# A gated cross-attention block on one core: TensorE's hand-written order dealt anew, an 8-bit ending, and a small VectorE pair moved to GpSimd

## The chip, the core and the metric

One Trainium2 chip, one of its cores. The metric is the device time of one execution in microseconds (us), the median of the runs shown. Before the change: 680.97 (three runs, 680.14 to 683.22).

## What is computed

x is 2048 x 256, the context 1601 x 192. A cross-attention of 16 heads of 16 is added to x, then a feed-forward layer whose activations and weights are rounded to 8-bit steps. Cut to what matters:

```python
def xattn(x, context):                       # x is layernormed
    q, k, v = x @ Wq.T + bq, context @ Wk.T + bk, context @ Wv.T + bv
    attn = softmax(einsum('ihd,jhd->hij', q, k) / 4)
    return einsum('hij,jhd->ihd', attn, v).reshape(2048, 256) @ Wo.T + bo

def fake_quant(x, clip):                     # one scale for the whole tensor
    scale = sigmoid(clip) * max(abs(x)) / 127
    return clip(round(x / scale), -128, 127) * scale

def ffn(x):                                  # 256 -> 704 -> 256, weights rounded by rows
    xq = fake_quant(x, clip_x)
    h = fake_quant(silu(xq @ Wg.T) * (xq @ Wu.T), clip_down)
    return h @ Wd.T

x = x + tanh(g_xattn) * xattn(layernorm(x), ctx)
x = x + tanh(g_ffn) * ffn(layernorm(x))
```

## The kernel before

The program writes each engine's instructions and all semaphores by hand. It has three stages.

**Start.** K, Q and V are computed. Q and K are split into two parts each (terms with a rounded and a rest part), laid out so that one matmul over 64 rows gives a head's scores for 128 keys.

**Attention groups.** There are 4 blocks of 512 queries (NB) and 4 groups of 4 heads (NG), so 16 groups, numbered n. A group has three kinds of TensorE work, on the same engine in a fixed order:

- *scores*: 52 tiles (13 key tiles of 128 by 4 heads), `score_tile` (line 919), each 128 keys x 512 queries into one of three banks of PSUM (`score_bank`). ScalarE makes the exponential of each (line 741) into `probs`. A tile may overwrite its bank when the exponential three tiles back is done.
- *maxima*: the maximum of the scores over all keys has to be known ahead of a group, so scores are computed once more in another layout for the group that comes next or after it: 26 chunks of two halves (`max_half`, line 897), reduced by VectorE from PSUM (lines 1201 and 1204; 24 wide chunks, 2 narrow ones) in a ring of two (MXR).
- *products*: probabilities times V, `product` (line 930), in 52 quarters (13 key tiles x 4 quarters of the queries), accumulated in bank SCR.

The list `ORDER` says how they are dealt: each entry (a visit) holds a section of pairs (scores, maxima halves) and then a number of product quarters. Scores run 8 tiles ahead of the group (AHEAD), so the last tiles scored in a group belong to the next one. Score tiles and halves lie on rows 0 to 63 or 64 to 127, alternately. In group 14 only the first `WHOLE` entries are used, then the remaining key tiles one by one; group 15 has no maxima and goes key tile by key tile, with extra matmuls of the output projection and of weight transpositions between (EXTRA).

When a group's products are done, ScalarE copies the sum bank to `U` (`output_out`, line 732) at its place in ScalarE's queue, ahead of exponential number 8 of the next group. The next group's first product waits for it. SyncE sends the sums of U through memory, VectorE inverts them (line 1226), SyncE spreads the reciprocals to R (lines 504, 508), GpSimd multiplies U by R (`output`, line 631).

The negative maxima of group n + 1 are turned by VectorE in the middle of group n (`turn_maxima`, lines 1209 and 1212) and split into a rounded part and a rest (`part_maxima`, lines 1218 and 1220). SyncE (`shift`, lines 450 and 453) then writes both parts into the shift rows of QS, with two steps of transfers and a wait at the end; in its queue this stands behind the reciprocals of group n - 1. In every second group the transfers of line 515 follow at once. TensorE's first score of group n + 1 waits for `shift_in`.

**End.** The last group's U is copied by ScalarE, then transposed, inverted and multiplied by VectorE (lines 1363 to 1371), while TensorE runs projection matmuls (984). x is normalised a second time; the largest absolute value goes over all partitions. Rounding x uses the addition of a large constant (MAGIC): scale and add in float32 (`round_x` on VectorE, line 1407, and line 782 on ScalarE), subtract and cap above (1415), cap below (1416). TensorE transposes the four blocks (`turn_x`, line 1070), the first right after warming matmuls (`keep_warm`, line 868), the others between the first gate/up tiles; ScalarE (776) and VectorE (1428) copy two each. 24 gate/up tiles follow (line 1093) through four pairs of banks: ScalarE makes silu (793) and for two tiles in three also scales the other half (795), GpSimd multiplies (647) or VectorE does both (1438), VectorE takes absolute maxima (1445). After warming matmuls around one small matmul (1098) the 16 down products (1107) follow, in four blocks of four. Each block's `hid` is rounded by the same MAGIC passes, dealt to ScalarE (799, 803), GpSimd (653) and VectorE (1459, 1467, 1468, 1480). VectorE scales the products (1486), GpSimd or VectorE adds x (656, 1489), SyncE stores.

Of the kernel before, what the change touches and what calls it, by code (L numbers as in the profile page):

```python
# [25 lines left out]
I32 = mybir.dt.int32  # L26
F32R = mybir.dt.float32r
# [135 lines left out]
def build(nc, x, ctxT, WqT, WkT, WvT, WoP, bq, bk, bv, bo, wg, wu, wd, g_x, g_f, clip_x, clip_d, out):  # L163
    with ExitStack() as ctx:
# [44 lines left out]
        magic = sb("magic", [P, 1])  # L209
        unmagic = sb("unmagic", [P, 1])  # L210
# [23 lines left out]
        xqT = probs[:].rearrange("p a b n -> p (a b n)").bitcast(BF16)[:, TOK * D:2 * TOK * D].rearrange("p (a n) -> p a n", a=HALVES)  # L234
        qs = QSf[:, :]
# [108 lines left out]
        LENT, LOWERED = 3, 4  # L344
# [4 lines left out]
        direct = lambda k: k + 1 - pooled(k)  # L349

# [196 lines left out]
        def _(pool):  # L547
# [55 lines left out]
            for e in PARTED[HOST + 2:]:  # L603
                if e == ("q", 0, 2):
                    const(10, pool.tensor_copy(identb[:, :], ident[:, :]))
                    pool.memset(R[:, :], 1.0)
                    pool.memset(magic[:, :], MAGIC)
                    const(11, pool.memset(unmagic[:, :], QMAX + 1 - MAGIC))
# [51 lines left out]
        def _(act):  # L660
# [102 lines left out]
            output_out(NB - 1, NG - 1)  # L763
# [15 lines left out]
            for n in (1, 3):  # L779
                if n == 3:  # L780
                    act.wait_ge(xn2_ready, 2)
                act.activation(xn2(n), xn2(n), ACT.Identity, scale=col(INVX), bias=magic[:, 0:1]).then_inc(f_u, 1)
            for n in range(2):
                turned_x(n)
# [753 lines left out]
```

## Time and profile before

| | us |
|---|---|
| median of three runs | 680.97 |
| profiled execution | 679.81 |
| its span, first to last instruction | 678.0 |
| TensorE busy | 642.7 (95%) |
| VectorE busy | 596.7 (88%) |
| ScalarE busy | 527.0 (78%) |
| GpSimd busy | 114.3 (17%) |
| exponentials, line 741, 832 of them | 436.9 |
| wide maxima, line 1201, 384 of them | 450.3 |

Busy times of matmuls overlap and their ends are modelled, so a busy TensorE isn't one at its peak. Engines are named in rows as PE (TensorE, with PEld its weight loads), DVE (VectorE), ACT (ScalarE), POOL (GpSimd) and SPq (SyncE's DMA issues). In brackets stands how long the engine was idle ahead of the instruction, and what released it.

### The profile page before, as it was taken

What the parts mean: (1) busy time and instruction counts of PE and PEld (TensorE: products, weight loads), DVE (VectorE), ACT (ScalarE), POOL (GpSimd) and SP (SyncE); (2) the same over time, 40 slices, a digit from 0 to 9 for tenths busy, and PEclk for the clock granted to TensorE, in tenths of its full rate; (3) what the DMA queues carried; (4) which work ended last, traced back from release to release, by engine and by line L of the source; (5) the groups of instructions that cost most, each with busy time, mean ns of one, the idle gap of its engine ahead of it and who ended that gap; (6) DMA issues with size and microseconds to landing.
All of it is one profiled execution on the core that took longest, in us unless ns stands there. A gap on an engine that the chain in (4) does not pass through costs nothing.

```text
span 678.0 us, 13956 instructions
## 1 busy us (share of the span) xinstructions
PE 642.7 (95%) x5601; PEld 313.5 (46%) x5604; DVE 596.7 (88%) x755; ACT 527.0 (78%) x982; POOL 114.3 (17%) x117
## 2 busy tenths in 40 slices
PE   8888999999999999999999999999999999998986
PEld 6534443534353434343444444444444444457473
DVE  6797799989899999999999999999999985678886
ACT  3256788888887879787988898988888887765965
POOL 4615703100000000000000000000000003201845
PEclk9999999999999999999999999999999999999999
DMA  8666600200100010000000010101000001000003
GB/s 213 180 208 198 221 2 27 54 27 12 34 13 26 13 32 13 26 19 27 22 16 19 27 30 9 43 5 33 10 11 9 6 11 53 10 1 1 0 1 125
DMA packets 26995, 30.33 MB, mean 45 GB/s; under 512 B 12001, under 2 KB 18658, under 8 KB 26930
## 3 DMA queue, kind: packets, MB, share of 16 engines
q1 hardware_dynamic: 25330, 26.55, 13.7%
q0 software_dynamic: 560, 2.16, 1.0%
q8 instruction: 44, 0.72, 0.5%
q10 hardware_dynamic: 1040, 0.72, 0.4%
q14 instruction: 21, 0.17, 0.1%
HBM read 17.32 MB, written 7.93 MB: 37 GB/s over the span
## 4 chain that ended last, share of the span: by engine, by line
PE 75%; ACT 12%; DVE 9%; issue 2%; DMA 1%; ACTq 0%; DVEq 0%
PE PS L930 30%; PE PS L919 21%; PE PS L897 15%; ACT probs L741 6%; DVE mx L1201 4%; PE PS L995 2%; PE PS L857 2%; PE PS L868 2%; ACT KSf L799 1%; ACT V L793 1%; ACT big L803 1%; ACT U L732 1%; DMA probs<-in_WkT 1%; ACT V L795 1%; PE PS L824 1%
## 5 line engine op out<-in xcount | busy, mean ns | idle before, releaser
L741 ACT ACTIVATE probs<-PS 128x512 f32<-128x512 f32 (+1 forms) x832 | 436.9, 601 | 85.1 <-PE PS L919 73.9
L1201 DVE TENSOR_REDUCE mx<-PS 128x2 f32<-128x1024 f32 x384 | 450.3, 1218 | 40.5 <-PE PS L897 37.7
L930 PE MATMUL PS<-probs,V 128*32 128x128 f32 (+4 forms) x3048 | 240.6, 408 | 13.7 <-ACT U L732 13.2
L897 PE MATMUL PS<-KS,QS 64*128 64x512 f32 (+1 forms) x1024 | 238.3, 402 | 8.1 <-DVE mx L1201 7.3
L919 PE MATMUL PS<-QS,KS 64*128 64x512 f32 (+1 forms) x832 | 244.3, 437 | 0.8 <-ACT probs L725 0.8
L919 PEld LDWEIGHTS PS<-QS,KS 64*128 64x128 f32 (+1 forms) x832 | 111.0, 180 | 110.5 <-ACT probs L741 95.1
L897 PEld LDWEIGHTS PS<-KS,QS 64*128 64x128 f32 x1024 | 114.4, 185 | 72.1 <-DVE mx L1201 43.6
L930 PEld LDWEIGHTS PS<-probs,V 128*32 128x32 f32 (+1 forms) x3048 | 67.0, 108 | 120.2 <-issue 60.1
L631 POOL TENSOR_TENSOR big<-U,R 128x512 f32<-128x512 f32 x15 | 19.3, 1285 | 427.0 <-DMA R<-r_scr 427.0
L868 PE MATMUL PS<-ident 128*128 128x128 f32 x214 | 27.2, 291 | 1.8 <-POOL ident L554 1.8
L868 PEld LDWEIGHTS PS<-ident 128*128 128x128 f32 x214 | 26.8, 207 | 2.6 <-POOL ident L554 1.8
L1204 DVE TENSOR_REDUCE mx<-PS 128x8 f32<-128x528 f32 x32 | 22.7, 708 | 2.6 <-PE PS L897 0.7
L1093 PE MATMUL PS<-probs,QSf 128*128 128x512 bf16 (+1 forms) x93 | 21.8, 380 | 2.3 <-ACT probs L776 1.3
L647 POOL TENSOR_TENSOR KSf<-V 128x512 f32<-128x512 f32 x15 | 18.8, 1270 | 11.9 <-ACT V L795 11.9
L1275 DVE SCALAR_TENSOR_TENSOR x_sb<-PS,scal,x_sb 128x512 f32<-128x512 f32 x8 | 6.0, 751 | 15.9 <-PE PS L995 14.6
L565 POOL TENSOR_TENSOR probs<-probs 128x512 f32<-128x512 f32 (+2 forms) x11 | 13.0, 1183 | 35.5 <-ACT probs L725 35.4
L1107 PE MATMUL PS<-QSf,big 128*128 128x256 bf16 x96 | 14.0, 275 | 3.1 <-DVE big L1468 1.9
L793 ACT ACTIVATE V<-PS,winv 128x512 f32<-128x512 f32 (+1 forms) x24 | 16.2, 719 | 0.5 <-PE PS L1093 0.5
L857 PE MATMUL PS<-big,probs 128*128 128x512 f32 x32 | 15.6, 611 | 0.8 <-ACT big L701 0.8
L1093 PEld LDWEIGHTS PS<-probs,QSf 128*128 128x128 bf16 (+1 forms) x96 | 8.7, 99 | 14.3 <-issue 3.1
L1445 DVE TENSOR_REDUCE hmx<-KSf 128x1 f32<-128x512 f32 (+1 forms) x24 | 15.0, 672 | 0.0
L596 POOL TENSOR_SCALAR xn<-xn,winv 128x256 f32<-128x256 f32 (+1 forms) x14 | 7.2, 533 | 45.6 <-DVE winv L1191 45.6
(156 smaller groups left out, 365.1 us busy)
## 6 DMA issues: line engine op xcount, KB each, us to landing
QS<-q_scr SPq DMA_DIRECT2D x42, 128.0 KB
q_scr<-probs SPq DMA_DIRECT2D x7, 512.0 KB, 3.2
KS<-k_scr SPq DMA_DIRECT2D x6, 400.2 KB, 4.6
out<-xn SPq DMA_DIRECT2D x16, 128.0 KB, 1.7
R<-r_scr SPq DMA_DIRECT2D x60, 32.0 KB, 1.8
x_sb<-in_x SPq DMA_DIRECT2D x3, 512.0 KB, 6.5
KS<-probs SPq DMA_DIRECT2D x12, 100.1 KB, 2.9
KS<-probs SPq DMA_DIRECT2D x12, 100.0 KB, 2.4
```

The costliest lines, as they stand in the source:

```text
L631: pool.tensor_tensor(dst, U[:, n % 2, :], R[:, :], ALU.mult).then_inc(u_free, 1)
L647: pool.tensor_tensor(hid[0:r, i, QB * n:QB * n + QB], silu[0:r, k % 4, :], upb[0:r, k % 4, :], ALU.mult).then_inc(h_pool, 1)
L741: act.activation(probs[0:r, (i // GH) % PRING, j, :], PS[0:r, score_bank(i), :], ACT.Exp, scale=SCALE).then_inc(exp_done, 1)
L793: act.activation(silu[0:r, k % 4, :], PS[0:r, 2 * (k % 4), :], ACT.Silu, scale=winv[0:r, 0, i:i + 1]).then_inc(silu_ready, 1)
L857: mm = pe.matmul(dst[:, :], wq_sb[:, a, P * m:P * m + P], xnT[:, a, QB * c:QB * c + QB], start=(a == 0), stop=(a == 1))
L868: pe.matmul(PS[:, bank, 0:P], ident[:, :], ident[:, :], start=True, stop=True)
L897: mm = pe.matmul(PS[:, bank, k * w:k * w + w], QR[r0:r0 + HALF, g, p, P * t:P * t + P], KR[r0:r0 + HALF, PAIRS * g + p, n0:n0 + w], start= ...
L919: pe.matmul(PS[0:r, score_bank(i), :], KR[r0:r0 + HALF, PAIRS * g + p, P * kt:P * kt + r], QR[r0:r0 + HALF, g, p, :], start=True, stop=Tru ...
L930: mm = pe.matmul(PS[32 * j:32 * j + 32, SCR, P * q0:P * q1], V[0:r, kt, GH * g + j, :], probs[0:r, (KT * n + kt) % PRING, j, P * q0:P * q1 ...
L1093: mm = pe.matmul(PS[0:r, 2 * (k % 4) + w, :], wT[:, w, a, P * i:P * i + r], xqT[:, a, QB * n:QB * n + QB], start=(a == 0), stop=(a == 1))
L1201: dve.tensor_reduce(top[:, p, :, t], PS[:, bank:bank + 2, :], AX.X, ALU.max).then_inc(mx_reduced, 1)
L1204: dve.tensor_reduce(top[:, p, :, :], src, AX.X, ALU.max).then_inc(mx_reduced, 1)
```

## The change

`ORDER` is replaced: 17 visits instead of 19, the first of which now begins with a section and not with a product. `part_maxima` goes from VectorE to GpSimd for every group but the first; there each call stands behind `output` of two groups earlier, so the parts of group n + 1 stand behind the multiplication of group n - 1. ScalarE no longer copies the last U; VectorE reads the bank. x and h are rounded by writing 8-bit integers in one instruction (`xi`, `hi`) and one copy that widens them to bfloat16 (`widen_x`, `widen_h`), where there were MAGIC passes and caps; the four gate/up tiles ahead of the ring use two pairs of banks (`gu_pair`), and the transpositions of x stand one by one between them. VectorE copies three of the four transposed blocks. GpSimd rounds part of all four blocks of h. The down products run over the rows of hid forwards and backwards in turn.

```diff
 ORDER = [
-    ([], 1),
-    ([(2, 2), (1, 0)], 3),
-    ([(0, 2), (3, 2)], 4),
-    ([(1, 1), (1, 1)], 1),
-    ([(1, 1), (1, 1)], 3),
-    ([(0, 2), (3, 2)], 5),
+    ([(2, 2), (1, 0)], 4),
+    ([(1, 2), (2, 1)], 3),
+    ([(0, 1), (2, 2), (1, 0)], 3),
+    ([(1, 2), (2, 0)], 3),
     ([(0, 2), (3, 2)], 3),
-    ([(2, 2), (1, 0)], 2),
-    ([(1, 2), (2, 2), (1, 0)], 1),
-    ([(0, 2), (2, 0)], 3),
-    ([(2, 2), (1, 1)], 3),
-    ([(0, 1), (2, 1), (1, 1)], 3),
+    ([(0, 2), (3, 0)], 3),
+    ([(0, 2), (2, 1), (1, 1)], 3),
+    ([(1, 2), (2, 2), (1, 2), (2, 0)], 3),
+    ([(1, 2), (2, 1)], 4),
+    ([(1, 1), (1, 1), (1, 1)], 3),
     ([(2, 2), (1, 0)], 3),
     ([(0, 2), (3, 2)], 3),
-    ([(1, 2), (2, 0)], 3),
-    ([(1, 1), (1, 2), (1, 0)], 3),
-    ([(1, 2), (2, 1)], 3),
-    ([(2, 2), (1, 0)], 3),
-    ([(1, 2), (2, 2)], 2),
+    ([(1, 1), (1, 1), (1, 0)], 2),
+    ([(0, 2), (2, 0)], 3),
+    ([(0, 2), (2, 1), (1, 1)], 3),
+    ([(1, 1), (1, 1), (1, 0)], 3),
+    ([(0, 2), (2, 2)], 3),
 ]
...
+        def gu_pair(k):
+            return k % 2 if k < 4 else (k - 2) % 4
...
+            def part_maxima(n):
+                pool.wait_ge(nm_ch, 3 * n + 2)
+                pool.wait_ge(m_out, 64 * n)
+                pool.tensor_scalar(nparts[:, 0, :].bitcast(F32R), nmT[:, :], 1.0, 0.0, ALU.mult, ALU.add).then_inc(nm_ch, 1)
+                pool.wait_ge(nm_ch, 3 * n + 3)
+                pool.tensor_tensor(nparts[:, 1, :], nmT[:, :], nparts[:, 0, :], ALU.subtract).then_inc(nparts_ready, 1)
+            part_maxima(1)
             round_weight(0)
...
                 output(n)
+                if n + 2 < NB * NG:
+                    part_maxima(n + 2)
...
-            for n in range(1, NB):
-                h = hid[:, LENT:IT - 1, QB * n:QB * n + QB]
-                pool.tensor_scalar(h, h, col(INVH), MAGIC, ALU.mult, ALU.add).then_inc(hp_ready, 1)
+            for n in range(NB):
+                i0 = LENT + 1 if n == 0 else LENT
+                pool.tensor_scalar(hi[:, i0:IT - 1, QB * n:QB * n + QB], hid[:, i0:IT - 1, QB * n:QB * n + QB], col(INVH), 0.0,
+                                   ALU.mult, ALU.add).then_inc(hp_ready, 1)
...
-            output_out(NB - 1, NG - 1)
...
             for n in range(NB):
-                i0, i1 = (OWN, IT - 1) if n == 0 else (0, LENT)
-                round_h(n, P, i0, i1)
+                round_h(n, P, *((OWN, LENT + 1) if n == 0 else (0, LENT)))
                 round_h(n, ILAST, IT - 1, IT)
-                if n:
-                    act.wait_ge(hu_ready, 2 * n + 2)
-                    lower_clip_h(n, P, 0, LENT)
-                    act.wait_ge(hp_ready, n)
-                    lower_clip_h(n, P, LENT, LOWERED)
-                    lower_clip_h(n, ILAST, IT - 1, IT)
...
-                if k == 1:
-                    turn_x(1)
-                    turn_x(2)
-                if k == 2:
-                    turn_x(3)
-                if k in (0, 2):
-                    pe.wait_ge(turned_act, 1 if k == 0 else 2)
-                if k == 2:
-                    pe.wait_ge(turned_dve, 2)
-                if k >= 4:
-                    tile_read(pe, k - 4)
+                if 1 <= k <= 3:
+                    turn_x(k)
+                if k == 0:
+                    pe.wait_ge(turned_act, 1)
+                if k == 4:
+                    pe.wait_ge(turned_dve, 3)
+                if gu_before(k) is not None:
+                    tile_read(pe, gu_before(k))
...
-                                (turn_maxima, part_maxima)[i](n + 1)
+                                if i == 0:
+                                    turn_maxima(n + 1)
...
-            dve.wait_ge(u_ready, n + 2)
-            dve.transpose(UT[:, :], U[:, n % 2, :]).then_inc(u_ch, 1)
+            dve.wait_ge(probs_free, KT * n + KT + PRING)
+            dve.transpose(UT[:, :], PS[:, SCR, :]).then_inc(u_ch, 1)
...
+                link(dve.tensor_scalar(xi[:, 4 * n:4 * n + 4, :], xn2(n), col(INVX), None, ALU.mult))
+            def widen_x(n):
...
+                dve.tensor_copy(xq[:, 4 * n:4 * n + 4, :], xi[:, 4 * n:4 * n + 4, :]).then_inc(f_xq, 1)
...
+            link(dve.tensor_scalar(hi[:, 0:OWN, 0:QB], hid[:, 0:OWN, 0:QB], col(INVH), None, ALU.mult))
+            widen_h(0, P, 0, OWN)
+            dve.wait_ge(hu_ready, 1)
+            widen_h(0, P, OWN, LENT + 1)
+            dve.wait_ge(hp_ready, 1)
+            widen_h(0, P, LENT + 1, IT - 1)
+            dve.wait_ge(hu_ready, 2)
+            widen_h(0, ILAST, IT - 1, IT)
```

## Rows read from the trace of the kernel before

**Rows 1.** Windows, one group: window, its length, busy time of each engine (with its instructions).

```profile
core 0: us, PE busy (x) PEld busy (x) DVE busy (x) ACT busy (x) POOL busy (x), PEclk, DMA share, GB/s
308.84:341.48 32.64, 31.77 (x320) 14.50 (x316) 30.26 (x32) 27.84 (x54) 1.28 (x1) 1.00 0.08 21
```

**Rows 2.** Timeline of ScalarE (start, length, instruction): first and fourteenth copy of U.

```profile
111.11 0.62 ACT L732 ACTIVATE U<-PS 128x512 f32<-128x512 f32 x1
...
539.39 0.62 ACT L732 ACTIVATE U<-PS 128x512 f32<-128x512 f32 x1
```

**Rows 3.** Timeline of TensorE in the group of rows 1.

```profile
309.79 0.42 PE L930 MATMUL PS<-probs,V 128*32 128x128 f32 x8 [0.87 <-ACT U L732]
310.14 0.49 PE L919 MATMUL PS<-QS,KS 64*128 64x512 f32 x2
...
311.03 0.85 PE L930 MATMUL PS<-probs,V 128*32 128x384 f32 x8
311.81 0.49 PE L897 MATMUL PS<-KS,QS 64*128 64x512 f32 x2
...
322.25 0.50 PE L919 MATMUL PS<-QS,KS 64*128 64x512 f32 x1
...
323.91 0.43 PE L930 MATMUL PS<-probs,V 128*32 128x128 f32 x8
...
336.70 0.64 PE L919 MATMUL PS<-QS,KS 64*128 64x512 f32 x2
...
339.78 0.49 PE L919 MATMUL PS<-QS,KS 64*128 64x512 f32 x1
...
340.91 0.64 PE L930 MATMUL PS<-probs,V 65*32 65x256 f32 x8
342.43 0.32 PE L930 MATMUL PS<-probs,V 128*32 128x128 f32 x4 [0.88 <-ACT U L732]
```

**Rows 4.** Timeline of VectorE: a subtraction, then reciprocal, cast and subtraction a group later.

```profile
294.34 1.16 DVE L1220 TENSOR_TENSOR nparts<-nmT,nparts 128x32 f32<-128x32 f32 x1
...
322.82 0.24 DVE L1226 RECIPROCAL rsum<-sums 128x16 f32<-128x16 f32 x1
...
327.63 0.17 DVE L1218 CAST nparts<-nmT 128x32 fp32r<-128x32 f32 x1
327.83 0.19 DVE L1220 TENSOR_TENSOR nparts<-nmT,nparts 128x32 f32<-128x32 f32 x1
```

**Rows 5.** Timeline of GpSimd: a 128x256 scaling, and the multiplication in both groups.

```profile
71.28 0.48 POOL L616 TENSOR_SCALAR bo_sb<-bo_sb,scal 128x256 f32<-128x256 f32 x1
...
294.17 1.29 POOL L631 TENSOR_TENSOR big<-U,R 128x512 f32<-128x512 f32 x1 [29.23 <-DMA R<-r_scr]
...
329.65 1.28 POOL L631 TENSOR_TENSOR big<-U,R 128x512 f32<-128x512 f32 x1 [34.20 <-DMA R<-r_scr]
```

**Rows 6.** Timeline of SyncE's queue: the transfers right behind the shift's last wait.

```profile
301.43 2.50 SPq L515 DMA_DIRECT2D big<-big  x4
```

**Rows 7.** Timeline of TensorE at the end.

```profile
609.73 9.99 PE L868 MATMUL PS<-ident 128*128 128x128 f32 x88
...
621.63 0.81 PE L1093 MATMUL PS<-probs,QSf 128*128 128x512 bf16 x3 [1.34 <-ACT probs L776]
...
651.31 5.52 PE L868 MATMUL PS<-ident 128*128 128x128 f32 x48
658.72 10.44 PE L1107 MATMUL PS<-QSf,big 128*128 128x256 bf16 x72 [1.89 <-DVE big L1468]
670.38 3.52 PE L1107 MATMUL PS<-QSf,big 128*128 128x256 bf16 x24 [1.22 <-DVE big L1480]
```

**Rows 8.** Timeline of ScalarE in gate/up: silu of the first tile and of tile 3.

```profile
623.85 0.68 ACT L793 ACTIVATE V<-PS,winv 128x512 f32<-128x512 f32 x1
...
627.45 0.69 ACT L793 ACTIVATE V<-PS,winv 128x512 f32<-128x512 f32 x1 [0.18 <-PE PS L1093]
```

**Rows 9.** Timeline of VectorE, first block of hid.

```profile
652.39 0.75 DVE L1459 TENSOR_SCALAR KSf<-KSf,scal 128x1024 f32<-128x1024 f32 x1
654.11 2.65 DVE L1467 TENSOR_SCALAR big<-KSf 128x2560 bf16<-128x2560 f32 x1 [0.96 <-ACT KSf L799]
```

More of the change, by code:

```diff
@@ L26 @@
 I32 = mybir.dt.int32
+I8 = mybir.dt.int8
 F32R = mybir.dt.float32r
@@ L342, in parts_of @@
             return k_parts[:, :, KCH[e[2]][0]:KCH[e[2]][0] + width(e)]
-        LENT, LOWERED = 3, 4
+        LENT = 3
         OWN = 2
@@ L349, in build, with gu_bank, gu_before @@
         direct = lambda k: k + 1 - pooled(k)
+        def gu_pair(k):
+            return k % 2 if k < 4 else (k - 2) % 4
+        def gu_bank(k):
+            return 2 * gu_pair(k)
+        def gu_before(k):
+            return max([q for q in range(k) if gu_pair(q) == gu_pair(k)], default=None)
         def tile_read(eng, k):
@@ L781, in _ @@
                     act.wait_ge(xn2_ready, 2)
-                act.activation(xn2(n), xn2(n), ACT.Identity, scale=col(INVX), bias=magic[:, 0:1]).then_inc(f_u, 1)
-            for n in range(2):
-                turned_x(n)
+                act.activation(xi[:, 4 * n:4 * n + 4, :], xn2(n), ACT.Identity, scale=col(INVX)).then_inc(f_u, 1)
+            turned_x(0)
             act.wait_ge(scales_ready, 1)
@@ L1101, in _ @@
             for t in range(TOK):
-                pe.wait_ge(hq_ready, 4 * (t // 4) + 2)
+                pe.wait_ge(hq_ready, 4 + 2 * (t // 4))
                 if t >= 6:
                     pe.wait_ge(y_tmp, t - 5)
-                for i in range(IT):
+                for k in range(IT):
+                    i = k if t % 2 == 0 else IT - 1 - k
                     r = irows(i)
-                    mm = pe.matmul(PS[:, t % 6, 0:D], hq[0:r, i, P * t:P * t + P], wdT[0:r, i, :], start=(i == 0), stop=(i == IT - 1))
+                    mm = pe.matmul(PS[:, t % 6, 0:D], hq[0:r, i, P * t:P * t + P], wdT[0:r, i, :], start=(k == 0), stop=(k == IT - 1))
                 mm.then_inc(d_mm, 1)
@@ L1370, in _ @@
             dve.wait_ge(odd_free, 2 * NB)
-            dve.tensor_tensor(OdT[:, 1, :], U[:, 1, :], R[:, :], ALU.mult).then_inc(u_free, 1)
+            dve.tensor_tensor(OdT[:, 1, :], PS[:, SCR, :], R[:, :], ALU.mult).then_inc(u_free, 1)
             dve.wait_ge(sig_ready, 1)
@@ L1405, in round_x @@
             def round_x(n):
-                chained[0] += 1
-                dve.tensor_scalar(xn2(n), xn2(n), col(INVX), MAGIC, ALU.mult, ALU.add).then_inc(stat_ch, 1)
-            def clip_x(n):
+                link(dve.tensor_scalar(xi[:, 4 * n:4 * n + 4, :], xn2(n), col(INVX), None, ALU.mult))
+            def widen_x(n):
                 if n % 2:
                     dve.wait_ge(f_u, n // 2 + 1)
-                else:
-                    dve.wait_ge(stat_ch, chained[0])
-                link(dve.tensor_scalar(xq[:, 4 * n:4 * n + 4, :], xn2(n), -MAGIC, QMAX, ALU.add, ALU.min))
-                dve.tensor_scalar(xq[:, 4 * n:4 * n + 4, :], xq[:, 4 * n:4 * n + 4, :], -QMAX - 1, None, ALU.max).then_inc(f_xq, 1)
+                dve.tensor_copy(xq[:, 4 * n:4 * n + 4, :], xi[:, 4 * n:4 * n + 4, :]).then_inc(f_xq, 1)
             round_x(0)
-            clip_x(0)
+            widen_x(0)
             dve.tensor_scalar(winv[:, 0:2, :], wsc[:, 0:2, :], col(SX), None, ALU.mult).then_inc(scales_ready, 1)
-            clip_x(1)
+            widen_x(1)
             round_x(2)
-            clip_x(2)
-            clip_x(3)
-            for n in range(2, 4):
+            widen_x(2)
+            widen_x(3)
+            for n in range(1, 4):
                 dve.wait_ge(tr_mm, n + 1)
@@ L1454, in _, with widen_h, widen_rows @@
             dve.sem_inc(sch_ready, 1)
[L1456 to L1480 removed]
+            def widen_h(n, r, i0, i1):
+                dve.tensor_copy(hq[0:r, i0:i1, QB * n:QB * n + QB], hi[0:r, i0:i1, QB * n:QB * n + QB]).then_inc(hq_ready, 1)
+            def widen_rows(n):
+                dve.wait_ge(hp_ready, n + 1)
+                dve.wait_ge(hu_ready, 2 * n + 1)
+                widen_h(n, P, 0, IT - 1)
+                dve.wait_ge(hu_ready, 2 * n + 2)
+                widen_h(n, ILAST, IT - 1, IT)
             def scaled(n):
@@ L1498, in _ @@
                 if n + 2 < NB:
-                    clip_h(n + 2)
+                    widen_rows(n + 2)
 def _wo_rows(wo):
```

54 lines of the change are left out of this document (13 added, 41 removed).

## The prediction

> **What bounds the kernel now.** I read the stretches of one group first, because sixteen groups (four blocks of queries by four groups of heads) make 85% of the span. In a group of 32.64 us TensorE is busy for 31.77, VectorE for 30.26, ScalarE for 27.84 [rows 1]. Three engines are nearly full and hand each other work through small rings, so what counts is not one engine's sum but where TensorE's written-out order makes it idle. The copies of U mark the groups' ends: from the first (111.11) to the fourteenth (539.39) there are 13 groups of 32.94 on average [rows 2], 0.3 more than the clean group of rows 1.
>
> TensorE's own row of time [rows 3] gives me the price list. A product of one quarter takes 0.35 (309.79 to 310.14), of three 0.78 (311.03 to 311.81): 0.135 for the change of work plus 0.2133 a quarter. A section of five scores and maxima takes 0.89 (310.14 to 311.03), one of seven 1.13 (339.78 to 340.91): the tiles go in pairs on the two halves of the rows, 0.21 plus 0.23 a pair, and an odd tile pays for a pair. The section with the narrow chunks takes 1.66 (322.25 to 323.91). The last product (two quarters) starts at 340.91, is paid for at 341.48, and the next group's first one starts only at 342.43: 0.95 lost, 0.88 of it shown as a wait for ScalarE's copy of U. I call P the moment when the last product of the group before is paid for; for the group of rows 1 that is 308.84.
>
> **The new order, priced.** The old list has 19 visits, the new one 17, both with 52 scores, 52 half chunks and 52 quarters. Old: 19 x 0.135 + 11.09 for the quarters = 13.66; sections of two, three and four pairs 3 x 0.67 + 9 x 0.90 + 5 x 1.13, and 1.66, = 17.42; together 31.08. New: 17 x 0.135 + 11.09 = 13.39; sections 0.67 + 11 x 0.90 + 4 x 1.13, and 1.66 + two pairs = 2.12, = 17.21; together 30.60. So 0.48 less. Second, the new list begins with five tiles (0.90) and then the product, where the old one began with a product. These five tiles need no U: their scores are numbers 8 to 10, whose banks are freed by exponentials ahead of the copy. They lie in the 0.95 of the U wait, of which 0.05 is left. The old group's other losses are 32.64 - 31.08 - 0.95 = 0.61. At most 1.4 a group could come back.
>
> **VectorE's pair, moved.** The cast and the subtraction take 0.17 and 0.19 [rows 4], so VectorE's 30.26 becomes 29.9. They also end a collision: the subtraction at 294.34 took 1.16 instead of 0.19 while GpSimd's multiplication ran from 294.17 for 1.29 [rows 4, 5]; in four of the 13 groups this is so, and 4 x 0.97 / 13 = 0.3 a group is the whole excess of the mean over the clean group. The Trainium skill, SBUF — State Buffer, section "Who interferes with whom", says that a VectorE instruction with two SBUF inputs and a GpSimd instruction that reads SBUF exclude each other; by that rule the collision is no accident of this run, and the reductions from PSUM that stay are untouched. The trace agrees.
>
> With 29.9 against 30.6, VectorE has 0.7 of slack in a group instead of 2.4, ScalarE about 2.8. Walking down the new list with the prices above, chunks 3 to 18 of a group come faster than VectorE takes them, and the section with six scores (ring of three banks) comes faster than ScalarE takes them. I get 0.3 to 1.2 of such waits where the old order had 0.61, and take 0.85.
>
> **What the pair now waits for.** On GpSimd the pair stands behind the multiplication of the group before. VectorE's reciprocal comes at P + 14.0 (322.82) [rows 4], and the ten chunks ahead of it are the same in both lists, so I take P + 13.7. The multiplication starts 6.8 after it (329.65), or about 4.8 after it where it came early (294.17, with the subtraction at 294.34 being 5.0 behind the reciprocal), and takes 1.28 [rows 5]. Then the pair. The nearest row is GpSimd's 128x256 scaling, 0.48 [rows 5]; for 32 elements I take 0.45 for both with their wait, bounds 0.3 and 1.2. Then SyncE's chain, which queues behind it: from the end of the subtraction (294.34 + 1.16 = 295.50) through six transfers in two steps to the transfer behind its last wait at 301.43: 5.9 [rows 6]. So the shift row lands at P + 26.1 to 28.1. It used to land at P + 25.1 (328.02 + 5.9), and the first score of the next group asked for it at 336.70, P + 27.9 [rows 3]. In the new list that score stands in the fifteenth visit, behind 14.28 of sections, 14 x 0.135 + 43 x 0.2133 = 11.06 of products and one pair of maxima (0.34): P + 25.7 plus waits, some 26.5. The cover of 2.8 is gone. TensorE, with everything queued behind that score, waits 0 to 2; I take 0.65.
>
> Sum: 30.60 + 0.05 + 0.85 + 0.65 = 32.15 a group. Against 32.94 that is 0.79 x 13 = 10.3. The first group and the front of the fifteenth (its U wait above all) follow the new list as well: 0.9. The last group keeps its kt-wise order: 0. The last U is no longer copied by ScalarE; that is worth 0, because projection matmuls cover the copy and VectorE's four steps until the last product with OdT, and if transposing from PSUM is slower they still do.
>
> **The end.** x: rounding straight to 8 bits and one widening replace three passes, but TensorE's warming matmuls run from 609.73 for 9.99 [rows 7], so the first transposition starts where it did. The first gate/up tile at 621.63 is now followed by its own ScalarE pass instead of by three transpositions and another copy: at about 622.5, not 623.85 [rows 7, 8]. ScalarE's passes then come 0.57 apart without a gap from 627.45 on (tile 3) [rows 8]; with the transpositions dealt between the tiles I get tile 3 at 626.4. Gain 1.05, bounds 0 and 1.5.
> h: at 658.72 the down products start, and warming ran from 651.31 for 5.52, to 656.83 [rows 7]. VectorE begins at 652.39 with 1024 elements in 0.75; the first block's conversions are 4096 elements in all, 3.0 at that pace, and 4.2 at the pace of the pass of 2560 in 2.65 [rows 9], so it is ready between 655.6 and 656.8. TensorE can't begin before 656.85. I take 657.0: 1.7. The wait of 1.22 ahead of the last block [rows 7] was for ScalarE's passes, which go: 0.9 of it back. Gain 2.6, bounds 0 and 4. An 8-bit source isn't in the trace; both paces above bound it, and the lower end of 0 stands for a pass still slower.
>
> Total 10.3 + 0.9 + 1.05 + 2.6 = 14.85. The profiled execution had a span of 678.0 inside 679.81, 1.2 below the median of 680.97; I expect a span of 663.2 and a median of 666.1.
>
> **The rivals.** *Shift row early enough* (0.2): the chain takes its short values, groups 31.5, 13 x 1.44 + 0.9 + 3.65 = 23.3: 657.7. For it: half of the groups have the short chain. *The coupling eats it* (0.17): waits of 1.2 in the rings and 1.1 for the shift, groups of 32.95, only 0.9 and the end gained: 676.5. For it: VectorE's slack falls from 2.4 to 0.7. *GpSimd and VectorE take turns at the end* (0.1): GpSimd's four roundings alternate with VectorE's five conversions. The pass at 654.11, 2.65 for 2560 elements while GpSimd rounded too, against 0.75 for 1024 [rows 9], may be such a turn. If every conversion after the first stood behind a GpSimd rounding of up to 1 (0.48 for 256 elements [rows 5] is the nearest, a fixed part in it), 3.5 is added to the 3.0: the first block is ready at 658.9, and the end gains only the 0.3 that is left: 14.85 - 2.3, 668.4. This is what the Trainium skill, SBUF — State Buffer, same section, has for a VectorE copy in a two-port mode: whoever starts first holds the shared ports for its whole instruction. *Slower* (0.08): one place, the score that asks for the shift row. The forecast turns into a loss once that wait averages over 1.8 a group, that is if the row lands at P + 28.3 on average; two GpSimd instructions of 1 each would do it. At P + 28.6 the wait is 2.1 and a group 33.6: 13 x 0.66 = 8.6 lost, 0.9 and 3.65 still won: 685. Against it: GpSimd's small rows. The forecast itself has 0.45, 661 to 672.
>
> **Numbers.** A measurement of this kernel tells about 0.5% (3.4 us) from no change, so faster means under 677.6. Forecast, early row and taking turns are all faster (0.75), of the coupling 0.1 of 0.17: 0.85. Same 0.07, slower 0.08. The range 656 to 679 leaves out the slower case and the tails.
>
> **What would show it.** Period of the U copies 32.15 (31.5: no shift wait; 33 and more: it rules). PE's first matmul of a group without a wait for U. A wait of TensorE's score on the transfers of the shift row in about half of the groups, and none for the early-row rival. No 1.16 on VectorE. The first ScalarE pass of gate/up 0.9 after the first tile. The first down product right behind the warming matmuls, and the last block without a wait. I am wrong if the period isn't between 31.3 and 33, or the stretch from the last U to the end shrinks by less than 2.

## The result, and the profile after

The changed kernel takes 662.4 us (median of four runs, 661.9 to 665.8), the kernel before 682.1 beside it (680.1 to 683.7; 680.97 was the median of the runs shown ahead). The ratio, estimated from all executions and not as the quotient of these two medians (which would be 0.9711), is 0.9726, with an interval of 0.9687 to 0.9765: 18.7 us less, 16 to 21 by the interval, where 14.85 was forecast. The profiled execution is the slowest of the four, 665.8 with a span of 663.7.

**Period of the groups.** The timeline of ScalarE shows the copies of U, first and fourteenth (the line is now 754):

```profile
114.45 0.60 ACT L754 ACTIVATE U<-PS 128x512 f32<-128x512 f32 x1
...
528.61 0.60 ACT L754 ACTIVATE U<-PS 128x512 f32<-128x512 f32 x1
```

(528.61 - 114.45) / 13 = 31.86 instead of 32.94 [rows 2]: 14.1 us of the gain are here. The first copy is 3.3 later than before. The windows of the trace say why (columns: window, then its length and the busy time of TensorE, its weight loads, VectorE, ScalarE and GpSimd, the granted clock, the DMA share and GB/s), and beside it stands a clean group:

```profile
34.00:50.00 16.00, 16.00 (x39) 8.03 (x39) 12.53 (x21) 6.58 (x15) 3.09 (x3) 0.50 0.73 204
273.95:305.54 31.59, 31.59 (x320) 15.29 (x316) 29.78 (x30) 27.93 (x54) 1.72 (x3) 1.00 0.06 12
```

From 34 to 50 us this one execution had 0.50 of the clock, 1.2 instead of 2.4 GHz, in a stretch whose program the change doesn't touch; the kernel before had 1.00 there, and TensorE had been busy for 6.8 of the 8 us ahead of it in both. Without it the span would be about 660.4 (four other executions of the changed kernel have 659.9 to 660.7), and the gain of the spans 17.6 instead of 14.3. The clean group has TensorE busy throughout, VectorE 29.8 instead of 30.26 and GpSimd 0.44 more [rows 1].

**TensorE in a group.** Its timeline: the end of one group, the front of the next, and the section of six scores with the narrow chunks.

```profile
273.41 0.85 PE L937 MATMUL PS<-probs,V 65*32 65x384 f32 x8
274.20 0.50 PE L926 MATMUL PS<-QS,KS 64*128 64x512 f32 x2
...
275.09 1.06 PE L937 MATMUL PS<-probs,V 128*32 128x512 f32 x8
...
286.82 0.50 PE L926 MATMUL PS<-QS,KS 64*128 64x512 f32 x1
...
289.41 0.86 PE L937 MATMUL PS<-probs,V 128*32 128x256 f32 x16
```

The last product is paid for at 274.20 (P), and the first of the next group starts at 275.09, right behind its section of 0.89: no wait for U, where rows 3 show one of 0.88. The cover is only just long enough. ScalarE's copy of U in this group runs from 274.33 for 0.60, to 0.16 ahead of the product, and the product's weight load still waits for it, as the list of waits from 144 to 560 us says (in all, times, longest):

```profile
PEld PS L937 <- ACT U L754: 4.8, 13, 0.4
```

The long section takes 289.41 - 286.82 = 2.59, by the price list 2.12. This group takes 31.48, the list says 30.60; of the 0.88 between them 0.47 are in this one section, the rest comes in pieces of 0.04 to 0.07.

**The pair and the shift row.** Timelines of VectorE (reciprocal), GpSimd and SyncE's queue in the same group; VectorE's line 1231 is the reciprocal of rows 4.

```profile
287.73 0.24 DVE L1231 RECIPROCAL rsum<-sums 128x16 f32<-128x16 f32 x1
```

```profile
292.86 1.28 POOL L650 TENSOR_TENSOR big<-U,R 128x512 f32<-128x512 f32 x1 [29.87 <-DMA R<-r_scr]
294.11 0.22 POOL L634 TENSOR_SCALAR nparts<-nmT 128x32 fp32r<-128x32 f32 x1
294.41 0.25 POOL L636 TENSOR_TENSOR nparts<-nmT,nparts 128x32 f32<-128x32 f32 x1
```

```profile
294.69 1.72 SPq L462 DMA_DIRECT2D m_scr<-nparts  x4
297.46 1.06 SPq L465 DMA_DIRECT2D QS<-m_scr  x2
299.96 2.49 SPq L527 DMA_DIRECT2D big<-big  x4
```

The reciprocal comes at P + 13.5, the multiplication 5.1 after it, the pair costs 0.52 behind it (to 294.66), SyncE's chain 5.3: the row is there at P + 25.8. The score that needs it starts at 300.67, P + 26.5, so this group has no wait. The two lists of waits, of the weight loads from 300 to 560 us and of the matmuls from 144 to 560, show how often it came too late (in all, times, longest):

```profile
PEld PS L926 <- DMA QS<-m_scr: 2.6, 5, 1.0
```

```profile
PE PS L926 <- DMA QS<-m_scr: 1.0, 3, 0.7
```

With 0.7 more on the weight loads ahead of 300 us that is some 0.3 a group. The longest of these waits, 1.0 ahead of the weight load at 491.45 (0.69 ahead of its matmul), stands in the group whose multiplication came early, 4.83 behind the reciprocal, and whose pair ended at 484.33. Here SyncE's transfers were late: the row landed 7.1 behind the pair.

```profile
484.07 0.26 POOL L636 TENSOR_TENSOR nparts<-nmT,nparts 128x32 f32<-128x32 f32 x1
```

```profile
491.43 2.49 SPq L527 DMA_DIRECT2D big<-big  x4
```

**The end.** The timelines of TensorE, VectorE, GpSimd and SyncE's queue:

```profile
609.67 1.04 PE L1097 MATMUL PS<-probs,QSf 128*128 128x512 bf16 x4 [1.12 <-ACT probs L797]
...
638.61 5.52 PE L875 MATMUL PS<-ident 128*128 128x128 f32 x48
643.97 3.20 PE L1112 MATMUL PS<-QSf,big 128*128 128x256 bf16 x24
647.60 9.87 PE L1112 MATMUL PS<-QSf,big 128*128 128x256 bf16 x72 [0.43 <-DVE big L1459]
```

```profile
639.69 0.75 DVE L1478 TENSOR_SCALAR probs<-KSf,scal 128x1024 int8<-128x1024 f32 x1
640.48 3.10 DVE L1459 CAST big<-probs 128x1024 bf16<-128x1024 int8 x4
643.50 1.12 DVE L1487 TENSOR_SCALAR QSf<-QSf,scal 128x256 f32<-128x256 f32 x1
```

```profile
647.96 11.65 POOL L678 TENSOR_TENSOR xn<-xn,x_sb 128x256 f32<-128x256 f32 x12 [2.35 <-DVE xn L1473]
```

```profile
660.02 1.92 SPq L554 DMA_DIRECT2D out<-xn  x4
```

The first block is ready at 643.58 and the down products begin right behind the warming matmuls, 5.36 after these began; before it was 7.41 [rows 7]. So 2.05 was won at the start of the down products. But from there to the end of the span it is now 19.73 and was 19.28: 0.45 lost. TensorE is done at 657.47, 6.2 ahead of the end, where it was 4.1 ahead before. GpSimd's twelve additions, 0.97 each, run until 659.6, and SyncE's queue issues the stores of the last four tiles behind that of the twelfth, 0.48 each. VectorE had finished these four tiles by 659.04.

### The profile page after: what moved, and what is told of

The parts are those of the page before. It is cut to its first block, busy times and chain, and to the rows that moved or that the text cites. A ratio compares the mean times of both kernels' runs of the same rounds, so it can differ in the third digit from the quotient of the medians.

```text
span 663.7 us, 13951 instructions
## 1 busy us (share of the span) xinstructions
PE 644.5 (97%) x5612; PEld 326.6 (49%) x5612; DVE 584.6 (88%) x713; ACT 515.9 (78%) x971; POOL 124.3 (19%) x146
## 4 chain that ended last, share of the span: by engine, by line
issue 57%; PE 25%; POOL 6%; DVE 5%; ACT 3%; DMA 1%; SPq 0%; POOLq 0%; ACTq 0%; DVEq 0%
PE PS L937 6%; PE PS L926 4%; PE PS L904 3%; POOL big L650 3%; DVE mx L1206 2%; PE PS L1002 2%; POOL xn L678 2%; PE PS L875 2%; PE PS L864 1%; ACT V L813 1%; PE PS L831 1%; PE PS L847 1%; PE PS L848 1%; PE PS L832 1%; DMA probs<-in_WkT 1%
## 5 line engine op out<-in xcount | busy, mean ns | idle before, releaser
L926 PE MATMUL PS<-QS,KS 64*128 64x512 f32 (+1 forms) x832 | 238.2, 430 | 2.5 <-DMA QS<-m_scr 1.0
L904 PE MATMUL PS<-KS,QS 64*128 64x512 f32 (+1 forms) x1024 | 233.4, 412 | 4.5 <-DVE mx L1206 3.6
L937 PE MATMUL PS<-probs,V 128*32 128x256 f32 (+5 forms) x3056 | 234.4, 407 | 1.0 <-ACT U L754 1.0
L926 PEld LDWEIGHTS PS<-QS,KS 64*128 64x128 f32 (+1 forms) x832 | 115.7, 180 | 96.2 <-ACT probs L763 78.2
L904 PEld LDWEIGHTS PS<-KS,QS 64*128 64x128 f32 x1024 | 110.2, 186 | 85.3 <-issue 42.4
L937 PEld LDWEIGHTS PS<-probs,V 128*32 128x32 f32 (+1 forms) x3056 | 69.7, 108 | 93.7 <-issue 69.6
L875 PEld LDWEIGHTS PS<-ident 128*128 128x128 f32 x214 | 26.5, 205 | 2.6 <-POOL ident L566 1.8
L1112 PE MATMUL PS<-QSf,big 128*128 128x256 bf16 (+1 forms) x96 | 12.8, 274 | 0.7 <-DVE big L1459 0.4
```

The source lines that it names most:

```text
L875: pe.matmul(PS[:, bank, 0:P], ident[:, :], ident[:, :], start=True, stop=True)
L904: mm = pe.matmul(PS[:, bank, k * w:k * w + w], QR[r0:r0 + HALF, g, p, P * t:P * t + P], KR[r0:r0 + HALF, PAIRS * g + p, n0:n0 + w], start= ...
L926: pe.matmul(PS[0:r, score_bank(i), :], KR[r0:r0 + HALF, PAIRS * g + p, P * kt:P * kt + r], QR[r0:r0 + HALF, g, p, :], start=True, stop=Tru ...
L937: mm = pe.matmul(PS[32 * j:32 * j + 32, SCR, P * q0:P * q1], V[0:r, kt, GH * g + j, :], probs[0:r, (KT * n + kt) % PRING, j, P * q0:P * q1 ...
```

## The experiments

My theory after this profile: TensorE's list is what a group costs; the U wait is gone because the list begins with a section; the moved pair is paid with shift waits that eat what it frees; the end is held by GpSimd's additions and the order of the stores. The rivals: the moved pair made the gain (the end of the collision, VectorE's slack), the order little; and the rings of VectorE and ScalarE, not TensorE's list, set the group. Times are medians, with the ratio to the kernel before and its interval. A period is the mean of the 13 from the first to the fourteenth copy of U, in one execution.

### Parts of the change alone

**The pair back on VectorE**, all else as changed:

```diff
-                pool.tensor_scalar(nparts[:, 0, :].bitcast(F32R), nmT[:, :], 1.0, 0.0, ALU.mult, ALU.add).then_inc(nm_ch, 1)
...
+                (turn_maxima, part_maxima)[i](n + 1)
```

> The changed kernel with the cast and the subtraction of the negative maxima back on VectorE, in every group. My theory (the new order gives nearly all of the groups' gain, the moved pair little): the subtraction meets GpSimd's multiplication in some groups and then takes 1.16 instead of 0.19, and VectorE has 0.36 a group more to do, while the waits for the shift row (about 3.5 us in all in the changed kernel) go. Period 31.9 to 32.3 instead of 31.86, so 0 to 6 us slower than the changed kernel and 0.972 to 0.982 of the kernel before. Rival (the collision and VectorE's load are what the order alone could not get past): period 32.6 or more, 10 us slower than the changed kernel, ratio 0.987 or more.

662.2, 0.9687 [0.9637, 0.9737]; span 657.0 and period 31.62. The pair on GpSimd gives nothing and costs 0.24 a group by the periods; the times alone don't separate this kernel from the changed one, as their intervals overlap. Nor was it needed against the collision. VectorE's timeline, and GpSimd's:

```profile
287.82 0.17 DVE L1212 CAST nparts<-nmT 128x32 fp32r<-128x32 f32 x1
288.03 0.19 DVE L1214 TENSOR_TENSOR nparts<-nmT,nparts 128x32 f32<-128x32 f32 x1
```

```profile
288.28 1.29 POOL L641 TENSOR_TENSOR big<-U,R 128x512 f32<-128x512 f32 x1 [29.55 <-DMA R<-r_scr]
```

In the new order the subtraction comes 4.59 after the reciprocal, not 5.01, and so just ahead of the multiplication, which never starts sooner than 4.8 after it. Every subtraction takes 0.19. The margin is small: the subtraction has ended 0.06 ahead of the multiplication in these rows.

**The old order with the rest of the change, and the end alone** (old order and pair on VectorE):

```diff
 ORDER = [
-    ([(2, 2), (1, 0)], 4),
+    ([], 1),
+    ([(2, 2), (1, 0)], 3),
...
```

> The changed kernel with the old list of 19 visits; pair on GpSimd and 8-bit ending kept. My theory: period near the old clean group, 32.64, because the collisions are gone and the old list asks for the shift row later (no wait for it); ratio to the kernel before 0.989 to 0.994. Rival (the moved pair is the main part of the gain): period under 32.2, ratio 0.985 or less.

> Only the 8-bit ending and the direct use of the last bank: old list, pair on VectorE. My theory: period 32.9 as before; from the first gate/up tile on 1.1 earlier and 1.6 more at the down products: 2.7 to 3.0 us faster than the kernel before, ratio 0.9955 to 0.9965. Rival (the ending is worth the 3.65 of the forecast plus more that the early clock loss hid): 0.993 or less.

676.2, 0.9914 [0.9885, 0.9942], period 32.77; and 679.7, 0.9957 [0.9927, 0.9988], period 33.01. In the latter the collision is there in five of the 13 groups, as in these rows of its VectorE and GpSimd:

```profile
298.27 1.16 DVE L1216 TENSOR_TENSOR nparts<-nmT,nparts 128x32 f32<-128x32 f32 x1
```

```profile
298.08 1.30 POOL L643 TENSOR_TENSOR big<-U,R 128x512 f32<-128x512 f32 x1 [29.23 <-DMA R<-r_scr]
```

So by the periods the moved pair is worth 0.24 x 13 = 3.1 us with the old order, near the 0.3 a group that I had priced; with the new order it costs as much. The edits are not additive. (The ratios of each two kernels that differ in the pair alone have overlapping intervals.) The order is worth 0.9726 against 0.9914, about 13 us, and 18 with the pair on VectorE in both (0.9687 against 0.9957).

**The new order with one product ahead of its first section:**

```diff
-    ([(2, 2), (1, 0)], 4),
+    ([], 1),
+    ([(2, 2), (1, 0)], 3),
```

> The changed kernel with its first visit split, so that a group begins with one product quarter as it did before; the same scores, halves and quarters follow. My theory (the section ahead of the first product hides the copy of U): TensorE's wait for the copy of U comes back, 0.9, and one change of work 0.13, so the period is 32.7 to 32.9, 13 to 14 us slower than the changed kernel, ratio 0.990 to 0.995. Rival (ring waits fill the place whichever comes first, since ScalarE and VectorE are nearly full): the wait appears but the period stays under 32.3, ratio 0.983 or less.

676.2, 0.9904 [0.9866, 0.9941], period 32.79, where the old order has 32.77. The product asks for U again (TensorE's timeline, a group's front, and TensorE's list of waits for the shift row from 144 to 540 us):

```profile
276.52 0.43 PE L938 MATMUL PS<-probs,V 128*32 128x128 f32 x8 [0.71 <-ACT U L755]
```

```profile
PE PS L927 <- DMA QS<-m_scr: 2.6, 3, 1.3
```

What covers ScalarE's copy is the section that stands ahead of the product. The groups of this kernel without a wait for the shift row take 32.4, so the edit costs them 0.9, some 12 us in 13 groups, and they stay 0.24 under the 32.64 of the old order. The rest of the mean comes from waits for the shift row, which make single groups up to 33.9 long.

### The wait for the shift row

**The pair ahead of the multiplication on GpSimd:**

```diff
-                output(n)
                 if n + 2 < NB * NG:
                     part_maxima(n + 2)
+                output(n)
```

> The changed kernel with GpSimd's pair ahead of its multiplication instead of behind it. My theory (the moved pair costs only through the chain to the shift row, which starts too late behind the multiplication): the pair is done 2 to 3 us earlier in a group, TensorE waits for the shift row nowhere, the period is 31.45 to 31.65 as with the pair on VectorE, 2.5 to 4 us faster than the changed kernel, ratio 0.966 to 0.970. Rival (GpSimd itself is the wrong place, each wait between engines costs something in the period): period 31.8 or more, no faster than the changed kernel.

660.1, 0.9686 [0.965, 0.9722], span 657.0, period 31.60, no wait for the shift row. It equals the kernel with the pair on VectorE (31.62), so 0.36 of VectorE's work in a group is worth nothing here, and the queue place ahead of the pair is what it cost.

**The pair later by 1.93**, behind twelve small fills of GpSimd that wait for each other:

```diff
+                    for k in range(12):
+                        pool.memset(scal[:, 17:24], 0.0).then_inc(idle_ch, 1)
+                        pool.wait_ge(idle_ch, 12 * n + k + 1)
                     part_maxima(n + 2)
```

> The changed kernel with twelve small memsets on GpSimd, each waited for, between its multiplication and the pair: about 1.5 to 2.5 us later, length to be read from the trace. My theory of the rival that I named in the prediction (the score that asks for the shift row has no cover left): each us of delay d beyond the present waits of some 0.25 a group arrives in the period in full once the row lands behind P + 26.5, so the period is 31.86 + d - 0.3 to 31.86 + d: with d = 2 33.5 to 33.9, slower than the kernel before in the groups, ratio 0.998 to 1.006. Rival (waits in the rings of ScalarE and VectorE absorb half of it): period under 33.2, ratio 0.992 or less.

694.9, 1.0189 [1.0144, 1.0233], period 34.03, longer than the 33.5 to 33.9 expected. The mechanism of my slower rival is there, TensorE waiting for the shift row in every group, but the size comes from two things. Windows of four groups in a row:

```profile
214.54:247.15 32.61, 31.75 (x318) 15.27 (x318) 29.87 (x30) 27.81 (x54) 2.92 (x15) 1.00 0.06 11
247.15:280.82 33.67, 31.75 (x318) 15.19 (x318) 29.87 (x30) 27.80 (x55) 2.92 (x15) 1.00 0.11 31
280.82:313.58 32.76, 31.76 (x318) 15.32 (x318) 29.85 (x30) 27.81 (x54) 2.92 (x15) 1.00 0.05 11
313.58:349.81 36.23, 34.41 (x318) 16.26 (x318) 30.90 (x30) 27.96 (x55) 2.92 (x15) 0.91 0.10 30
```

With the clock at 1.00, in seven of the last twelve groups, they take 32.5 to 33.7, 1.0 to 2.2 above the clean 31.5 and 32.9 on average: less than I expected, since the row had been early in most groups of the changed kernel (by 0.7 in the one shown above), so that only a part of the delay arrives. In the other five the clock is 0.91 to 0.95 and the group takes 34.5 to 36.2; they bring the mean above my range. Below are TensorE's waits in the second and the fourth of these groups, and windows of the fourth. In the fourth the clock is full until TensorE stands for 1.82, and after that falls to 1.2 GHz. In the second it stands for 1.92, and the clock stays full, so the length of the one wait does not decide it.

```profile
275.58 0.49 PE L930 MATMUL PS<-QS,KS 64*128 64x512 f32 x2 [1.92 <-DMA QS<-m_scr]
...
341.90 0.50 PE L930 MATMUL PS<-QS,KS 64*128 64x512 f32 x2 [1.82 <-DMA QS<-m_scr]
```

```profile
313.58:340.00 26.42, 26.42 (x260) 12.80 (x260) 24.91 (x25) 23.72 (x46) 2.92 (x15) 1.00 0.08 25
...
346.00:349.81 3.81, 3.81 (x28) 1.37 (x20) 2.48 (x3) 1.14 (x4) 0.00 (x0) 0.50 0.00 0
```

### The end

**The last four stores from ScalarE's queue:**

```diff
+            for t in range(TOK - 4, TOK):
+                act.wait_ge(y_last, t - TOK + 5)
+                act.dma_start(out[P * t:P * t + P, :], xn[:, t, :]).then_inc(stored, 16)
```

> The changed kernel, with the last four stores issued from ScalarE's queue; SyncE issues the first twelve. My theory (at the end the stores of VectorE's tiles stand in SyncE's queue behind the store of tile 11, which GpSimd's adds hold up to the end): the first down product starts as in the changed kernel, and from it to the end of the span it is 18.0 to 18.3 instead of 19.7, so 1.4 to 1.7 us faster. Rival (the end is bound by TensorE and VectorE, and the stores land as fast as they can): no change, within 0.3 us in that stretch.

661.1, 0.97 [0.9663, 0.9738]. From the first down product to the end of the span (timelines of TensorE and of ScalarE's queue; the span is 663.7, and its clock dropped early as well):

```profile
645.77 3.20 PE L1113 MATMUL PS<-QSf,big 128*128 128x256 bf16 x24
649.41 9.86 PE L1113 MATMUL PS<-QSf,big 128*128 128x256 bf16 x72 [0.44 <-DVE big L1460]
```

```profile
658.27 2.93 ACTq L824 DMA_DIRECT2D out<-xn  x4
```

663.7 - 645.77 = 17.93 instead of 19.73: 1.8 less, where 1.4 to 1.7 were expected. The stores of the last four tiles had stood behind GpSimd's. The Trainium skill, DMA: Bandwidth & Descriptors, section "Rules for kernel authors", says that spreading transfers over several issuing engines brings no bandwidth and saves sequencer time only. The trace agrees: the 1.8 is about the 1.92 that SyncE took to issue these four stores, one after the other, at the very end. They were issued there because the queue keeps its order and the twelfth tile was late; ScalarE's queue issues them from 658.27 on, beside SyncE's last ones.

**Four warming matmuls fewer ahead of the down products** (20 instead of 24):

```diff
-WARM, WARM_MOVE, WARM_X, WARM_H, WARM_D = 14, 3, 44, 22, 24
+WARM, WARM_MOVE, WARM_X, WARM_H, WARM_D = 14, 3, 44, 22, 20
```

> The changed kernel with 20 instead of 24 warming matmuls ahead of the down products. My theory: VectorE's first block is ready only 0.3 to 0.5 after the shorter warming ends, so the first down product starts 0.3 to 0.6 earlier, and as GpSimd's adds and the stores behind them bound the end, 0 to 0.3 of it arrives. Rival (the warming matmuls were what held the end): 0.9 earlier at the start and 0.9 at the end.

662.6, 0.9733 [0.9678, 0.9788]. The down products start 0.33 earlier, and nothing of it arrives: 25.07 from the warming's start to the end, with the changed kernel 25.09. TensorE is not what ends last there.

**Both repairs** (the pair first, and the two queues):

> The changed kernel with both repairs at once: GpSimd's pair ahead of the multiplication, and the last four stores issued by ScalarE's queue. If the two losses are separate places, they add: the group at 31.5 to 31.6 as with the pair first alone (31.60), and 17.9 to 18.3 from the first down product to the end of the span as with two queues alone (17.93). Over the changed kernel that is 13 x 0.25 = 3.3 and 1.8; the time 657 to 659.5, the ratio to the kernel before 0.963 to 0.967. Rival: the two overlap in something that I don't see (the end waits for another store once the groups come sooner), and the time stays at 660 to 661, as with one of them alone.

657.5, 0.9638 [0.9597, 0.968], span 655.0, period 31.62; from the first down product (636.81) to the end 18.2. The two add up, and this is the fastest of the kernels.

### Is it TensorE's list?

By the price list, an odd tile pays for a pair. So scores moved from the section of six into sections with a free place should make a group 0.23 shorter for each pair saved, if the list is what costs.

**Two scores moved** (against the kernel with both repairs), and, in the second diff, two maxima moved on top of it:

```diff
-    ([(0, 2), (3, 2)], 3),
+    ([(0, 2), (4, 2)], 3),
...
-    ([(0, 2), (2, 1), (1, 1)], 3),
-    ([(1, 2), (2, 2), (1, 2), (2, 0)], 3),
+    ([(0, 2), (2, 1), (2, 1)], 3),
+    ([(1, 2), (2, 2), (1, 2)], 3),
```

> The kernel with both repairs, and two of the six score products of the long section moved into other sections, where the price list has a free place. Theory (TensorE's own list of pairs is what a group costs, and the long section's 0.47 is a wait that comes of putting six narrow score chunks into one place): one pair of 0.23 goes, and part of the 0.47, so the group takes 31.0 to 31.3 and the time is 651 to 655. Rival (the rings behind TensorE, VectorE's 29.8 and ScalarE's 27.9 of work in 31.6, give the pace, and a wait that is taken away in one section comes back in another): the group stays at 31.45 to 31.6 and the time at 657 to 659.

```diff
-    ([(1, 2), (2, 2), (1, 2)], 3),
+    ([(1, 2), (2, 2), (1, 0)], 3),
...
-    ([(2, 2), (1, 0)], 3),
-    ([(0, 2), (3, 2)], 3),
+    ([(2, 2), (1, 1)], 3),
+    ([(0, 1), (1, 2), (2, 2)], 3),
```

> As the kernel with two score products spread, but with the leftover products of the last sections spread too, so that two pairs fewer are paid for in a group. Theory (TensorE's list): 2 x 0.23 = 0.46 and part of the 0.47 go, the group takes 30.6 to 31.0, the time is 647 to 652, the ratio 0.950 to 0.957. Rival (the rings of VectorE and ScalarE): the group stays above 31.4; with the same products and less slack it may even be longer, 31.6 to 32, if a section then asks for a tile that ScalarE still reads.

683.0, 1.000 [0.9973, 1.0026], group 33.07; and 699.1, 1.0235 [1.0199, 1.0271], group 34.28. (A group is here the mean of the twelve behind the first.) For the first kernel both theories failed: I expected a gain or nothing, and the groups became 1.6 longer. For the second I had allowed 31.6 to 32 if a section asks for a tile that ScalarE still reads; that happened, and waits for VectorE came on top, so that the groups became 2.8 longer. TensorE's timeline of the first of the two, in the section that now holds four scores:

```profile
353.44 0.50 PE L905 MATMUL PS<-KS,QS 64*128 64x512 f32 x2
353.78 0.64 PE L927 MATMUL PS<-QS,KS 64*128 64x512 f32 x3
354.92 0.49 PE L927 MATMUL PS<-QS,KS 64*128 64x512 f32 x1 [0.50 <-ACT probs L761]
...
355.58 0.85 PE L938 MATMUL PS<-probs,V 128*32 128x384 f32 x8
```

The section takes 2.14 instead of 1.13 by the list, the other one with four scores 2.08. There are three banks for scores: the fourth score of a section waits until ScalarE has read the first, whose own turn comes only behind a pair of maxima; then the pairs behind it are late too. The long section itself became 0.4 shorter, 2.58 to 2.19. The sum, 1.01 + 0.95 - 0.39 = 1.57, is the whole difference of the groups.

**The same sections, with the fourth score as far from the first as it goes:**

```diff
-    ([(0, 2), (4, 2)], 3),
+    ([(2, 4), (2, 0)], 3),
...
-    ([(0, 2), (2, 1), (2, 1)], 3),
+    ([(1, 1), (1, 1), (1, 1), (1, 1)], 3),
```

> The same sections with the same tiles as the kernel with two score products spread (group 33.08), but in the two sections that now hold four scores the first score stands first and the fourth last, with maxima between. Theory (a ring of three banks: a fourth score in one section waits until ScalarE has read the first one, and it costs most where the scores stand behind a pair of maxima; there the two sections took 2.14 and 2.08 instead of 1.13): the first score's bank is free 0.95 after the section's start, the fourth score's place is at 0.80, so each section takes 1.3 to 1.4, the group 31.4 to 31.8, the time 656 to 661. Rival (ScalarE's pace as a whole, or the scores' place in an earlier section, makes the loss, not their place within the section): the group stays at 32.5 to 33.1 and the time at 675 to 684.

670.4, 0.9843 [0.9789, 0.9898], group 32.25: 0.83 less than with the scores together, between what the two theories said. The first of the two sections in TensorE's timeline:

```profile
313.65 0.50 PE L927 MATMUL PS<-QS,KS 64*128 64x512 f32 x2
313.99 0.81 PE L905 MATMUL PS<-KS,QS 64*128 64x512 f32 x4
314.63 0.76 PE L927 MATMUL PS<-QS,KS 64*128 64x512 f32 x2
315.32 0.85 PE L938 MATMUL PS<-probs,V 128*32 128x384 f32 x8
```

It takes 1.67 instead of 2.14 (the other 1.71 instead of 2.08), and these two make up the 0.84. The place within the section is thus about half of the loss. The other half stays, 0.54 over the list here: I had taken the first score's bank to be free 0.95 after the section's start, and which of ScalarE's pass and VectorE's banks holds the last pair was not separated. The second kernel of the three, with maxima moved as well, adds waits for VectorE (0.84 ahead of one chunk); I didn't take it apart. Whether TensorE's list alone sets a clean group stays open, as no run took a pair away without adding a wait.

## Why the prediction was right, and where it was off

The direction and the order of size were right and rest on what I had named: the new list, and the section that covers the copy of U. Its terms against the runs:

- **The list and the U wait.** The clean group is 31.48 where 30.60 + 0.05 + 0.85 = 31.50 was forecast without the shift wait. That the section takes the U wait away is shown by the kernel with a product ahead of it. The losses in the rings are 0.88 for 0.85, more than half of them in the section that I had named. The 0.48 of fewer pairs and visits was not tested alone; what the kernel with a product ahead keeps over the old order, in groups without a shift wait, is 0.24.
- **The shift wait: the term that was mis-sized.** I took 0.65 of a possible 0 to 2; it is 0.26 (31.86 with it, 31.60 with the pair first). Of my links the multiplication comes 4.8 to 6.0 behind the reciprocal, 5.3 on average (4.8 to 6.8 forecast), and SyncE's chain takes 5.3 in the group shown, not 5.9, which I had from a single group; but it varies, up to 7.1. The 0.39 too much is 5.1 us in 13 groups. The group after the first copy of U, below, takes part of it back, so that the mean is 31.86, not 32.15: 0.29 x 13 = 3.8, nearly the whole difference between 14.85 and 18.7. The rival of the early row had this right for most groups.
- **The pair, credited for the wrong thing.** I let it end the collision. The order had already done that by making the subtraction come 0.4 sooner than the old one; in it the pair on GpSimd costs 3 us. Nothing in the sum shows this error, as the gain was counted once.
- **The group after the first copy of U.** I took 13 equal gains. That first period was 33.11 and is 33.28, as in the kernels with the pair first or on VectorE (33.2); the other twelve went from 32.93 to 31.74. TensorE there waits 1.4 for VectorE, which has more to do in it (31.4 instead of 29.7). And from the start to the first copy nothing was won: 110.4 to 111.5 in the kernels with the new order and a full clock until then (leaving out the two in which four scores stood close together), 111.11 before. The fifteenth group gave 0.8 of the 0.9.
- **The end.** x and gate/up: 1.09 (1.05 forecast). Down products start 2.05 earlier (1.7). The 0.9 of the last block's wait became a loss of 0.45: the waits of TensorE went, but GpSimd's additions (0.97 each, 0.74 to 0.81 before) and the stores behind them took their place. The forecast failed to ask what is late next at the very end; the kernel with two queues shows that 1.8 lay there.
- **Taking turns at the end.** The mechanism of this rival is in the trace, at a smaller size. The four conversions that take 3.10 are two of 1024 elements and two of 512. VectorE's conversion of 512 elements on 128 rows takes 1.26, one of 512 on 64 rows 0.40; in the kernel before, a pass of 512 on 128 rows from 32-bit numbers took 0.43 at 658.96. The timelines of VectorE and GpSimd show the first of them inside a rounding of GpSimd, and it ends 0.28 after that:

```profile
641.99 1.26 DVE L1459 CAST big<-probs 128x512 bf16<-128x512 int8 x1
```

```profile
640.91 2.06 POOL L674 TENSOR_SCALAR probs<-KSf,scal 128x1024 int8<-128x1024 f32 x1
```

The small pass at 643.50 takes 1.12 beside GpSimd, and took 0.34 in the kernel before with GpSimd idle. So the first block lost some 0.9 by turns, not 3.5: it took 3.9 from 639.69 on, where 3.0 to 4.2 was forecast. It didn't reach the time, because the warming matmuls ran until 644.13; with four fewer of them TensorE waited 0.39 for these conversions.

- **The last U** read from PSUM was worth nothing, as forecast.

Against the profiled spans: 14.1 in the periods, 0.8 in the fifteenth group, 2.7 from there to the end, less 3.3 for the clock, are the 14.3 between 678.0 and 663.7.

## What to carry to other kernels

When an order is dealt anew, first look for what now stands between an asynchronous result and the instruction that asks for it: one section ahead of one product was worth about 12 us here, while the small work moved to the idle engine cost 3, because it joined a queue with a late instruction ahead of it. Test parts of a change in the state in which they will be used, since the moved pair gained with the old order what it lost with the new. And a price list of instructions holds only as long as no section asks for more banks than the ring has: saving one pair of 0.23 made a group 1.6 longer.

## What the runs showed of the hardware

- A wait of TensorE can cost more than itself. With the pair delayed by 1.93 and matmul waits of 0.77 to 2.09, the groups at full clock lost 1.0 to 2.2 over the clean ones, those with a granted clock of 0.91 to 0.95 lost 3.0 to 4.8. Two kernels with the pair behind the multiplication (two queues, less warming) had 0.95 in the group after the first copy of U as well, and took 34.6 for it instead of 33.3.
- The clock can be at 1.2 GHz for 16 us (34 to 50) in one execution and at 2.4 in others of a program that is the same up to there; it cost about 3.3 us.
- VectorE's widening of 512 elements from 8-bit integers took 0.40 on 64 rows, and 1.26 on 128 rows when it began 1.08 into a GpSimd rounding of 2.06. It ended 0.28 after that rounding.
- VectorE's subtraction of two 128x32 operands in SBUF takes 0.19 alone and 1.16 when GpSimd's multiplication has begun 0.19 ahead of it, in five of 13 groups of the kernel with the ending alone: it ends when that ends (299.43 and 299.38).
